# Three bf16 parts against fp32r pairs, and products in halves and quarters of the array, in a cross-attention kernel

## The diff under test

Queries, keys, maxima and inverses are cut into two fp32r parts instead of three bf16 ones. A head then has three terms of 16 rows, 48, and 8 rows for the maxima, 56 in all, and heads lie in two halves of the rows (lanes, 64 rows each); products of the two lanes alternate. The inverses aren't stacked by DMA: each of four groups of 32 rows is multiplied with a table in its own quarter, high and low part into the same bank. Maxima are turned in fp32 before they are cut. Exponentials go four heads at a time, normalisations in steps of two places for one or two groups, and the reciprocal reads PSUM. All eight banks form one tensor, and a table says which bank each use takes; TensorE waits for the last use of each bank. All tables of times are new.

```diff
-NC, PLACES = 3, 7
+LANES = 2
+LANE = P // LANES
+NC, PLACES = 3, 8
 M = HD * PLACES
 SLOTS = NC * PLACES
-PARTS = 3
-QPART = [0, 0, 0, 1, 1, 2]
-KPART = [0, 1, 2, 0, 1, 0]
+LANE_PLACES = PLACES // LANES
+LANE_SLOTS = SLOTS // LANES
+LANE_HEADS = HEADS // LANES
+PARTS = 2
+QPART = [0, 0, 1]
+KPART = [0, 1, 0]
 NTERM = len(QPART)
 NROW = HD * NTERM
 SHIFT = PARTS * NSEG
-PAIRS = HEADS // 2
+DEEP = NROW + SHIFT
+TURNED = LANES * NSEG * LANE_HEADS
+R, HB = 3, 2
...
+FIRST_BANK = (((0, 1, 2),),)
+IP_BANK = (((3,), (4,), (5,)),)
+SMALL_BANK = (((5,),),)
+TURN_BANK = (((0,),),)
+LATE_BANK = (((1,), (2,), (2,)),)
+V_BANK = (((0,), (1,), (6,), (7,), (6,), (6,), (6,), (4,), (5,)),)
...
+NORM_BANK = (
+    ((6, 7, 0, 1), (0, 1, 4, 5), (6, 7, 2, 3)), ((0, 1, 6, 7), (6, 7, 4, 5), (0, 1, 6, 7)), ((0, 1, 6, 7), (2, 3, 0, 1), (0, 1, 2, 3)),
+    ((2, 3, 4, 5), (6, 7, 2, 3), (4, 5, 6, 7)), ((6, 7, 0, 1), (6, 7, 0, 1), (6, 7, 4, 5)), ((4, 5, 0, 1), (2, 3, 0, 1), (4, 5, 2, 3)),
+    ((4, 5, 0, 1), (2, 3, 4, 5), (6, 7, 2, 3)), ((4, 5, 6, 7), (2, 3, 4, 5), (0, 1, 2, 3)),
+)
...
+def holders(order, banks):
+    latest, before = {}, {}
+    for use in order:
+        name, b, x = use
+        mine = banks[name][b][x]
+        before[use] = []
+        for bank in mine:
+            if bank in latest and (latest[bank], bank) not in before[use]:
+                before[use].append((latest[bank], bank))
+            latest[bank] = use
+    return before
...
-        q_part = sb("q_part", [M, QP, PARTS, NC, S], BF16)
-        q_rest = sb("q_rest", [M, NC, S], F32)
-        q_stack = sb("q_stack", [NROW + SHIFT, R, SLOTS, S], BF16)
-        k_blk = sb("k_blk", [M, PARTS, B, NC, NKEY], BF16)
-        k_stack = sb("k_stack", [NROW + SHIFT, KR, PLACES, 2, NC, NKEY], BF16)
-        m_sb = sb("m_sb", [P, R, 2, NSEG, SLOTS], F32)
...
-        a_ps = ps("a_ps", [P, 2, 512], F32)
-        b_ps = ps("b_ps", [P, 2, 512], F32)
-        r_ps = ps("r_ps", [P, 2, 512], F32)
-        t_ps = ps("t_ps", [P, 2, 512], F32)
+        banks = ctx.enter_context(nc.psum_tensor("banks", [P, 8, 512], F32))
...
+            def stack_queries(b, x):
+                term, lane = divmod(x, LANES)
+                if b >= R and x == 0:
+                    sp.wait_ge(b_done, G * (b - R + 1))
+                if QPART[term] == 0:
+                    sp.wait_ge(q_copied, NC * b + NC)
                 else:
-                    dst, src = k_stack[row:NROW:NTERM, e, :, :, :, :], k_blk[:, part, b:b + 2, :, :]
-                sp.dma_start(dst, src).then_inc(k_first if b == 0 else k_in[e], 16)
-            def stack_maxima(b, _):
-                sp.wait_ge(mt_copied, b + 1)
-                sp.dma_start(q_stack[NROW:, b % R, :, :], m_t[:, :, :]).then_inc(m_in[b % R], 16)
-            def stack_inverses(b, part):
-                i = b % HB
-                if b >= HB and part == 0:
-                    sp.wait_ge(r_done, PAIRS * (b - HB + 1))
-                sp.wait_ge((i_hi, i_mid, i_lo)[part], b + 1)
-                sp.dma_start(inv_stack[32 * part:32 * part + 32, i, :, :], inv_part[:, part, :]).then_inc(inv_in[i], 16)
...
-            def scores_for_max(b, a):
-                i = b % R
-                if a == 0:
-                    pe.wait_ge(q_in[i], 16 * NTERM * (b // R + 1))
-                    keys_in(b)
-                    if b == 0:
-                        pe.wait_ge(k_rest, KT_LATE)
-                if a > 0 or b > 0:
-                    pe.wait_ge(max_done, 5 * b + a)
-                for bank, (half, g) in enumerate(A_BANKS[a]):
-                    for j in range(4):
-                        n = 4 * g + j
-                        last = nc.tensor.matmul(a_ps[:, bank, j * NKEY:(j + 1) * NKEY], q_stack[0:NROW, i, n, half * P:(half + 1) * P],
-                                                key_slot(b, n)[0:NROW, :], start=True, stop=True)
+            def in_lane(stack, b, lane, slot, rows):
+                return stack[LANE * lane:LANE * lane + rows, b % R, slot, :]
+            def scores_for_max(b, g):
+                if g == 0:
+                    pe.wait_ge(q_in[b % R], 16 * NTERM * LANES * (b // R + 1))
+                    pe.wait_ge(k_in[b % R], 16 * NTERM * LANES * (b // R + 1))
+                banks_free("maxima", b, g)
+                out = two("maxima", b, g)
+                for half in range(2):
+                    for j in range(2):
+                        for lane in range(LANES):
+                            at = (2 * j + half) * NKEY
+                            last = nc.tensor.matmul(out[:, lane, at:at + NKEY], in_lane(q_stack, b, lane, 2 * g + j, NROW)[:, half * P:(half + 1) * P],
+                                                    in_lane(k_stack, b, lane, 2 * g + j, NROW), start=True, stop=True)
                 last.then_inc(a_done, 1)
...
             def transpose_max(b, _):
                 if b == 0:
                     pe.wait_ge(load_in["ident"], 16)
-                pe.wait_ge(m_lo, b + 1)
-                t_bank_free("turn", b, 0)
-                for third in range(NC):
-                    for half in range(2):
-                        rows = m_part[:, half, :, :].rearrange("p a s -> p (a s)")[:, third:PARTS * NSEG * SLOTS:NC]
-                        last = nc.tensor.transpose(mt_bank(b)[:, third, half * P:(half + 1) * P], rows, ident[:, :])
+                pe.wait_ge(max_done, G * (b + 1))
+                banks_free("turn", b, 0)
+                out = bank("turn", b, 0)
+                for half in range(2):
+                    rows = m_sb[:, b % R, :, :, :, :, half].rearrange("p l s g j -> p (l s g j)")
+                    last = nc.tensor.transpose(out[0:TURNED, half * P:(half + 1) * P], rows, ident[:, :])
                 last.then_inc(mt_done, 1)
...
-            def scores(b, u):
-                i, n = b % R, PAIRS * b + u
-                if u == 0:
-                    if b == 0:
-                        pe.wait_ge(load_in["shift0"], 16)
-                    if b == 2:
-                        pe.wait_ge(load_in["shift1"], 16)
-                    pe.wait_ge(m_in[i], 16 * (b // R + 1))
-                if n >= 2:
-                    pe.wait_ge(exp_done, n - 1)
-                for h in range(2):
-                    last = nc.tensor.matmul(pair(b_ps, n)[:, h, :], key_slot(b, 2 * u + h), q_stack[:, i, 2 * u + h, :], start=True, stop=True)
+            def scores(b, g):
+                if g == 0:
+                    if b < R:
+                        pe.wait_ge(load_in["shift"], 16 * LANES)
+                    pe.wait_ge(m_in[b % R], 16 * PARTS * LANES * (b // R + 1))
+                banks_free("scores", b, g)
+                out = two("scores", b, g)
+                for j in range(2):
+                    for lane in range(LANES):
+                        last = nc.tensor.matmul(out[0:NKEY, lane, j * S:(j + 1) * S], in_lane(k_stack, b, lane, 2 * g + j, DEEP),
+                                                in_lane(q_stack, b, lane, 2 * g + j, DEEP), start=True, stop=True)
                 last.then_inc(b_done, 1)
...
-            def reciprocals(b, u):
-                i, n = b % HB, PAIRS * b + u
-                if n == 0:
-                    pe.wait_ge(load_in["bcast"], 16)
-                    pe.wait_ge(v_cast, NVT)
-                    pe.wait_ge(k_rest, NKT)
-                if u == 0:
-                    pe.wait_ge(inv_in[i], 16 * PARTS * (b // HB + 1))
-                if n >= 2:
-                    pe.wait_ge(p_done, n - 1)
-                for h in range(2):
-                    g, j = divmod(2 * u + h, 4)
-                    last = nc.tensor.matmul(pair(r_ps, n)[:, h, :], bcast_sb[:, 4 * (g // 4) + j, :], inv_stack[:, i, g % 4, :], start=True, stop=True)
+            def reciprocals(b, y):
+                if b == 0 and y == 0:
+                    pe.wait_ge(bcast_ready, 1)
+                if y == 0:
+                    pe.wait_ge(i_low, b + 1)
+                banks_free("spread", b, y)
+                groups = spreads(b)[y]
+                for at, g in enumerate(groups):
+                    for part, of in enumerate((inv_hi, inv_lo)):
+                        for j in range(4):
+                            rows = slice(32 * j, 32 * j + 32)
+                            last = nc.tensor.matmul(bank("spread", b, y, j)[0:NKEY, at * S:(at + 1) * S], bcast[rows, g, :], of[rows, b % HB, :],
+                                                    start=(part == 0), stop=(part == 1))
                 last.then_inc(r_done, 1)
...
-            def mid_k(_, t):
-                act.wait_ge(k_rest, t + 1)
-                nc.scalar.activation(k_view(1, t), k_shape(rest[:, t % 2, :], t), ACT.Copy).then_inc(k_mid, 1)
+                nc.scalar.activation(k_view(0, t), k_shape(k_bank(t), t), ACT.Copy).then_inc(k_high, 1)
...
             def high_q(b, c):
                 act.wait_ge(q_done, NC * b + c + 1)
-                if b > 0:
-                    act.wait_ge(q_lo, NC * (b - 1) + c + 1)
```

(208 more changed lines are left out.)

491 lines of the change are left out of this document (198 added, 293 removed), and 22 rows, old and new, of tables (EXPS, MAX_BANK, NORMALISE, NORMS).

## The computation

```python
q = heads(x @ to_q_w)                         # x: 64 x 256 x 320, 20 heads of 16
for s, n in (txt, 77), (obj, 4), (oth, 4), (ip, 35):
    k, v = heads(ctx[s] @ to_k_w[s]), heads(ctx[s] @ to_v_w[s])   # ctx: 64 x 120 x 512
    h[s] = softmax(q @ k.T / sqrt(16)) @ v    # a softmax of its own for each segment
out = (h[txt] + h[obj] + h[oth] + h[ip]) @ to_out_w + to_out_b + x
```

## Where the time went without the edit

| | |
|---|---|
| time, median of 3 runs | 222.11 us (221.5 to 224.06) |
| profiled execution, span of the slowest core | 221.4 us (cores 213.4 to 221.4) |
| TensorE, products | 191.3 us busy, 86% |
| VectorE | 145.7 us, 66% |
| ScalarE | 125.3 us, 57% |
| GpSimd | 112.1 us, 51% |
| transfers | 34.48 MB in 26625 packets, most under 2 KB |
| chain that ended last | TensorE 57%, DMA 12%, VectorE 11%, issue 5%, ScalarE 5% |

### Its profile

How to read it: one execution, slowest core, us unless ns; L and a number is a source line. 1 busy time by engine, 2 the same in 40 slices (tenths; PEclk the granted TensorE clock), 3 DMA queues, 4 the chain that set the end, 5 groups by cost and what they waited for, 6 DMA issues and landing times.

```text
span 221.4 us, 5098 instructions; the slowest of 8 cores (213.4 to 221.4 us)
## 1 busy us (share of the span) xinstructions
PE 191.3 (86%) x1906; PEld 149.6 (68%) x1906; DVE 145.7 (66%) x263; ACT 125.3 (57%) x301; POOL 112.1 (51%) x166
## 2 busy tenths in 40 slices
PE   0387899999967769899689999999999999989994
PEld 0377889999756545678365976976777657646553
DVE  1627551457644466469847997998886974859752
ACT  3339666860455384686932795577692856631230
POOL 0006899891476214367691367448281534445342
PEclk9999999999987695999979999999999999999999
DMA  6799579786659759469925448653823250402103
GB/s 148 228 299 349 174 197 249 149 252 189 185 141 306 203 146 232 106 177 203 184 55 150 134 128 179 146 193 81 196 95 86 83 150 3 141 18 96 59 4 118
DMA packets 26625, 34.48 MB, mean 156 GB/s; under 512 B 3416, under 2 KB 22608, under 8 KB 26576
## 3 DMA queue, kind: packets, MB, share of 16 engines
q1 hardware_dynamic: 25592, 31.57, 54.5%
q10 hardware_dynamic: 1008, 2.58, 3.7%
HBM read 15.55 MB, written 3.85 MB: 88 GB/s over the span
## 4 chain that ended last, share of the span: by engine, by line
PE 57%; DMA 12%; DVE 11%; issue 5%; ACT 5%; SPq 5%; POOL 2%; ACTq 1%; DVEq 0%; POOLq 0%
PE t_ps L801 8%; PE r_ps L788 8%; PE t_ps L772 7%; PE r_ps L613 7%; PE a_ps L735 5%; DMA q_stack<-q_part 5%; DMA wip_land<-in_wk 5%; PE b_ps L761 5%; DVE p_sb L1035 3%; PE t_ps L814 3%; DVE m_sb L1021 3%; PE t_ps L817 3%; PE t_ps L705 2%; SPq L521 2%; PE t_ps L709 2%
## 5 line engine op out<-in xcount | busy, mean ns | idle before, releaser
L1021 DVE TENSOR_REDUCE m_sb<-a_ps 128x8 f32<-128x616 f32 x80 | 46.0, 616 | 25.9 <-PE a_ps L735 25.7
L1035 DVE TENSOR_TENSOR p_sb<-r_ps,p_sb 120x512 f32<-120x512 f32 x80 | 51.7, 680 | 10.0 <-PE r_ps L788 9.7
L915 ACT ACTIVATE p_sb<-b_ps 120x512 f32<-120x512 f32 x80 | 45.6, 599 | 11.8 <-PE b_ps L761 11.3
L761 PE MATMUL b_ps<-q_stack,k_stack 108*120 108x256 bf16 x160 | 30.2, 285 | 4.4 <-ACT p_sb L915 2.6
L788 PE MATMUL r_ps<-inv_stack,bcast_sb 96*120 96x256 bf16 x160 | 30.7, 287 | 1.8 <-DVE p_sb L1035 1.6
L1111 POOL TENSOR_TENSOR att_lo<-t_raw,att_hi 128x256 fp32r<-128x256 f32 x24 | 17.5, 730 | 26.1 <-ACT t_raw L945 26.1
L735 PE MATMUL a_ps<-k_stack,q_stack 96*128 96x120 bf16 x320 | 24.7, 223 | 2.9 <-issue 1.7
L788 PEld LDWEIGHTS r_ps<-inv_stack,bcast_sb 96*120 96x120 bf16 x160 | 17.4, 135 | 13.2 <-DVE p_sb L1035 8.6
L1067 POOL TENSOR_TENSOR q_rest<-q_rest,q_part 112x256 f32<-112x256 f32 x24 | 18.0, 757 | 14.7 <-ACT q_rest L881 14.5
L761 PEld LDWEIGHTS b_ps<-q_stack,k_stack 108*120 108x120 bf16 x160 | 18.1, 137 | 10.5 <-ACT p_sb L915 5.6
L735 PEld LDWEIGHTS a_ps<-k_stack,q_stack 96*128 96x128 bf16 x320 | 20.0, 102 | 6.3 <-issue 3.8
(11 more groups left out here) (122 smaller groups left out, 403.8 us busy)
## 6 DMA issues: line engine op xcount, KB each, us to landing
q_stack<-q_part SPq DMA_DIRECT2D x48, 168.0 KB, 3.8
xres<-in_x SPq DMA_DIRECT2D x8, 320.0 KB, 3.5
out<-xres SPq DMA_DIRECT2D x8, 320.0 KB, 2.2
x_sb<-in_x_t SPq DMA_DIRECT2D x8, 256.0 KB, 4.1
k_stack<-k_blk SPq DMA_DIRECT2D x24, 78.8 KB, 3.1
k_stack<-k_blk SPq DMA_DIRECT2D x12, 157.5 KB, 4.4
inv_stack<-inv_part SPq DMA_DIRECT2D x24, 64.0 KB, 2.2
q_stack<-m_t SPq DMA_DIRECT2D x8, 126.0 KB
```

The lines of the kernel that those rows point to most:

```text
L761: last = nc.tensor.matmul(pair(b_ps, n)[:, h, :], key_slot(b, 2 * u + h), q_stack[:, i, 2 * u + h, :], start=True, stop=True)
L915: nc.scalar.activation(p_pair(n), pair(b_ps, n), ACT.Exp, scale=SCALE).then_inc(exp_done, 1)
L1021: nc.vector.tensor_reduce(dst(first, first + 1), src[:, :, :, at:at + n], AX.X, ALU.max)
L1035: nc.vector.tensor_tensor(p_pair(n), pair(r_ps, n), p_pair(n), ALU.mult).then_inc(p_done, 1)
```

## Expected

TensorE and VectorE together were taken to bind the steady part. VectorE's normalisations 5 us, its idle time at most 6 and the early stage 4, less about 3 given back: 222 - 12 = 210 us, range 199 to 225.

## Timing with the edit

Slower: a run takes 7.1% more time than it did.

| | before | after |
|---|---|---|
| time, median | 223.09 us (4 runs, 221.5 to 225.51) | 239.38 us (4 runs, 237.06 to 242.7) |
| profiled execution, slowest core | 221.4 us | 235.1 us |
| mean over its 8 cores | 217.8 us | 230.1 us |
| granted clock of the cores | 0.961 to 0.992 | 0.917 to 0.945 |

The ratio is 1.0707, with a 95% interval of 1.061 to 1.0804: slower by 7%. Of two kernels further down most executions had some cores at a lower clock than the rest, so for those two the mean over the cores is given beside the median.

A forecast was written before the change was run, and what follows sets the result against it.

The forecast's parts named there:

- what holds TensorE and VectorE in the steady part: From 120 to 180 us both engines bind the kernel; from 140 to 160 us TensorE is busy throughout, VectorE 93%.
- 5 us less on the other: VectorE's normalisations (51.7 us): 80 become 48 for the same elements, at an estimated 0.17 us of start each.
- The sum: Whole kernel: 222 - 12 = 210 us, after about 3 us given back by fewer, larger steps that hold four banks.
- The early stage: Shorter splits, lost third parts and inverses that need no transfer give an estimated 4 us.
- TensorE's saving: Products for maxima, scores and inverses, 52 us in eight batches: 20 to 25 us off, most not to be had.
- named the cause as possible: The 120-column products for the maxima may be bound by weight loads: 32-bit 180 ns for 112 columns, 16-bit 137 for 120.
- The way to slower: Loads into different row groups don't overlap: 10 us per batch instead of 6.5, kernel 250 us, half 236; slower over 1%: 0.15.

## Looking back

### Why the prediction was wrong

I forecast 210 us, and slower than 1% at 0.15; the kernel went from 223.09 to 239.38 us.

**The main cause.** The change doesn't make TensorE's work longer: at the full clock it is 172.5 us instead of 183.4, as mean over the cores. But TensorE runs dry, and its clock falls after the pauses. It starts 9.7 us later, idles 3.4 us more after that, and spends 28.4 us at half clock instead of 8.0, which is 10.2 us of time: 23.3 us lost for 10.9 gained. Three places stand behind it. The largest is the wait of each batch's scores for its own stacked maxima. With this wait alone taken away in batches 3 to 7 (their own maxima left out, all transfers still issued), the mean over the cores fell from 230.1 to 221.3 us, and the lowest time of the slowest core from 237.1 to 226.2 us; in the kernel before the same removal was worth nothing (ratio 0.999). The second is the order of the first loads: with it put back alone, TensorE started 12 us earlier and the kernel took 234.7 us. The third is the sync queue, which issues nearly all transfers: with the 48 of the keys issued from ScalarE instead, the kernel took 234.5 us. With all three edits together the mean over the cores was 212.9 to 216.6 us against 216.2 to 218.4 before the change.

**The step that failed: what holds TensorE and VectorE in the steady part.** I reasoned that two engines, both nearly full from 120 to 180 us, would stay so, and that less work on one plus 5 us less on the other would shorten the stretch. The sum had no term for the chain that each batch's scores wait for (turn of the maxima, roundings, issues, a transfer) and none for the clock. From 120 to 160 us TensorE was busy on one core 32.92 us at a clock of 0.79 where it had been 39.50 us at 1.00. Two things let the chain through. It grew: with the roundings moved behind the turn and four issues in place of one, the rows landed 8.4, 8.5 and 9.4 us after the turn in batches 3 to 5, as mean over the cores, instead of 5.3 to 5.4. And its cover didn't grow with it. In batch 3 three of five groups of the next maxima still stand ahead of the scores, and all cores waited; in batch 4 none do. The diff showed it: in the old tables the first maxima of batch 5 are at 1158 and the first scores of batch 4 at 1275, in the new ones they are at 1152 and 1146. I read the tables as new numbers and not as an order. How much of the wait each of the two is worth stays open: with maxima of batches 5 and 6 moved ahead of the scores of the batch before, the wait of batch 4 was gone on every core, but the kernel took 246.3 us, as the move made other waits.

**The early stage.** I counted 4 us of gain there for shorter splits. No run here shows that gain by itself. I overlooked that the new tables load the weights for the 35 tokens, for the first segment of 4 and for the queries ahead of three of the four parts that the first products need: the first product waited 18.4 us for its weights instead of 9.0.

**TensorE's saving.** I took 20 to 25 us; it was 10.9. The quarters gave nearly all that four side by side can (30 ns a product, a quarter of 110 being 27.5, but twice as many products), the halves gave 30% for the scores (77 ns instead of 110) and nothing for the maxima (59 instead of 52). There I had named the cause as possible: 128 fp32r columns load in 200 ns, 128 bf16 columns in 102. The Trainium skill, "TensorE: Matmul & The Clock Gate", section "Weight-path perf modes — Fast Weight Load (FWL) and DoubleRow", says that the fast load of weights is on with 128 of them and a type other than FP32; the two durations of this case agree with that.

**VectorE.** Right: its maxima took 45.9 us as before and its normalisations 47.5 instead of 51.7, a saving of 4.2 us where I had estimated 5 (0.13 us for each of 32 steps saved, and not 0.17). But VectorE wasn't what the time hung on: it was busy 60% of the span.

**The way to slower.** I named loads that don't overlap between row groups, so that each product of a batch costs 100 ns or more: 250 us, or 236 with half of it. This didn't happen: the products took 59, 77 and 30 ns, and work fell. That 236 lies near the measured time is chance; the way that did happen wasn't among my cases. I had also not asked what the clock does when the engine gets less to do: its 10.2 us are about as much as the saved work.

### What to carry to other kernels

Where a kernel's order is fixed by tables, read them first: list for each long chain how long it is and what the in-order engine does between its start and the work that waits for it, before and after. Work that is taken off a full engine can be worth nothing if a chain grows past what covers it, and the pause costs more than itself, because the clock drops after it. A change that bundles new arithmetic with a new schedule is two changes: here TensorE's work fell by 10.9 us, and start, waits and clock took 23.3.

### What the runs showed of the hardware

- Products in quarters of the array ran side by side: four of 32 rows start in 0.12 us, where two full ones took 0.22, 3.7 times the rate per product. The Trainium skill, "TensorE: Matmul & The Clock Gate", section "Measured speedup vs the span model", has 3.07 times for four such tiles with 512 columns; this case, with 256 columns and different work around it, shows somewhat more.
- Halves with fp32r weights gained with a wide stream and not with a narrow one: 256 columns streamed and 120 loaded took 77 ns, where full bf16 products took 110; 120 streamed and 128 loaded took 59 ns, against 52.
- After pauses of TensorE of 5 us and less the granted clock stood at half for 3.4 to 13.7 us, most of it with TensorE busy again: on core 0 the pause was from 139.0 to 143.4 us and the clock at half from 141.9 to 152.1 us, 8.8 of these 10.2 us with a product running.
- Transfers of the maxima's rows, 40 KB each into four partitions, landed 3.2 to 6.8 us after the last of each four was issued (core 0), hardly sooner than transfers of 192 KB (4.0 to 4.9 us, median).
- Moving issues to ScalarE's queue gained 4.9 us for 48 transfers of keys, which wait for nothing fresh, and lost 10 us for 32 of the maxima, which do.
